# A selective scan whose tiles hold four states by 32 channels, with folded sums and the u products shared by two engines

**Profile.** One profiled execution on the slowest core, in us unless ns is written; L12 is line 12 of the kernel. 1 busy time (PEld: TensorE's weight loads), 2 busy tenths in 40 slices (PEclk: granted clock), 3 DMA queues, 4 the chain that ended last, 5 costly groups with the idle time before them and its releaser, 6 DMA issues.

```text
span 5134.7 us, 40898 instructions
## 1 busy us (share of the span) xinstructions
PE 4496.1 (88%) x11530; PEld 2188.3 (43%) x11530; DVE 4406.6 (86%) x5224; ACT 2516.7 (49%) x4119; POOL 2716.9 (53%) x1546
## 2 busy tenths in 40 slices
PE   6888888888999999999998999999899999987667
PEld 3333333334444444444444444444444444443455
DVE  3999999999999999999999999999998999999212
ACT  3555555555454555545455554445555444554121
POOL 1555555555555555555555555555555555555121
PEclk9999999999999999999999999999999999999777
DMA  3222222122223321222332122232222223321100
GB/s 131 91 91 89 90 90 82 72 83 86 97 108 118 117 100 73 93 97 108 117 116 93 73 101 97 108 117 116 89 87 90 97 108 117 117 89 40 53 17 21
DMA packets 110921, 472.12 MB, mean 92 GB/s; under 512 B 11467, under 2 KB 61653, under 8 KB 67174
## 3 DMA queue, kind: packets, MB, share of 16 engines
q1 hardware_dynamic: 110694, 469.52, 24.0%
HBM read 441.69 MB, written 27.79 MB: 91 GB/s over the span
## 4 chain that ended last, share of the span: by engine, by line
PE 55%; DVE 19%; issue 11%; ACT 9%; POOL 5%; DMA 1%; SPq 0%; DVEq 0%; POOLq 0%; ACTq 0%
PE y L968 19%; DVE h L774 15%; PE fb L877 8%; PE fb L868 6%; PE mb L955 5%; POOL p L629 4%; PE mb L925 3%; ACT da L520 3%; PE mb L892 2%; DVE u L762 2%; PE y L965 2%; PE fb L856 2%; PE fb L861 2%; PE mb L939 1%; ACT L453 1%
## 5 line engine op out<-in xcount | busy, mean ns | idle before, releaser
L629 POOL TENSOR_TENSOR p<-h,c_rows 128x1024 f32<-128x1024 f32 x1024 | 2409.9, 2356 | 1997.5 <-DVE h L774 1253.6
L774 DVE TENSOR_TENSOR_SCAN h<-da,state,u 128x512 f32<-128x512 f32 x2048 | 2599.8, 1270 | 83.3 <-ACT da L520 81.3
L968 PE MATMUL y<-p,ident 128*128 128x512 f32 x4104 | 2120.1, 645 | 354.8 <-POOL p L629 354.1
L762 DVE TENSOR_TENSOR u<-dtx_ps,b_rows 128x512 f32<-128x512 f32 x2048 | 1422.1, 696 | 64.6 <-DMA b_rows<-bc 4.8
L520 ACT ACTIVATE da<-dt,a_neg 128x512 f32<-128x512 f32 x2048 | 1382.1, 713 | 83.5 <-DVE h L774 82.0
L968 PEld LDWEIGHTS y<-p,ident 128*128 128x128 f32 x4104 | 801.0, 203 | 1355.8 <-issue 792.0
L484 ACT ACTIVATE state<-h,carry 128x4 f32<-128x4 f32 x512 | 152.3, 297 | 1097.4 <-DVE h L774 1097.3
L877 PE MATMUL fb<-x_t,fw 128*128 128x512 f32 x1024 | 520.1, 633 | 46.2 <-ACT zs L469 23.0
L868 PE MATMUL fb<-xi,fw 128*128 128x512 f32 x1024 | 460.9, 592 | 5.6 <-ACT xi L462 5.6
L877 PEld LDWEIGHTS fb<-x_t,fw 128*128 128x128 f32 x1024 | 210.9, 209 | 344.2 <-issue 284.6
L868 PEld LDWEIGHTS fb<-xi,fw 128*128 128x128 f32 x1024 | 193.8, 190 | 253.2 <-issue 242.9
(11 more groups left out here) (124 smaller groups left out, 2925.3 us busy)
## 6 DMA issues: line engine op xcount, KB each, us to landing
b_rows<-bc SPq DMA_DIRECT2D x128, 1024.0 KB, 4.7
c_rows<-bc SPq DMA_DIRECT2D x128, 1024.0 KB, 4.8
fw<-in_fw SPq DMA_DIRECT2D x33, 2048.0 KB, 8.6
wbuf<-in_w SPq DMA_DIRECT2D x49, 1152.0 KB, 7.2
x_t<-in_x_t SPq DMA_DIRECT2D x33, 512.0 KB, 3.8
part_b<-stage SPq DMA_DIRECT2D x68, 128.0 KB, 1.7
part_f<-stage SPq DMA_DIRECT2D x64, 128.0 KB, 1.7
large<-part_f SPq DMA_DIRECT2D x28, 256.0 KB, 5.0
```

What stands on the lines that cost most here:

```text
L629: nc.gpsimd.tensor_tensor(p[:, to:to + 2, :], h[:, at:at + 2, :], c_rows[:, n:n + 2, :], ALU.mult).then_inc(s_mul, 1)
L762: nc.vector.tensor_tensor(u[s % 2][:, :], dtx_ps[i % 2][:, :], b_rows[:, n, :], ALU.mult).then_inc(s_u, 1)
L774: nc.vector.tensor_tensor_scan(h[:, s % RING, :], da[:, at, :], u[s % 2][:, :], state[:, win.d, s:s + 1], ALU.mult, ALU.add).then_inc(s_sc ...
L968: mm = nc.tensor.matmul(y[i % 2][:, :], ident[:, :], p[:, 2 * (j % SUMS) + n, :], start=False, stop=(m == MS - 1 and n == 1))
```

**Timings so far.**

| what | value |
|---|---|
| median of 3 runs | 5138.0 us (5137.45 to 5142.14) |
| profiled execution | 5136.5 us, span 5134.7 us |
| TensorE matmul busy | 4496.1 us, 88% |
| VectorE busy | 4406.6 us, 86% |
| ScalarE busy | 2516.7 us, 49% |
| GpSimd busy | 2716.9 us, 53% |
| DMA | 472.12 MB, mean 92 GB/s |
| mean granted TensorE clock | 0.919 |

**Computes.**

```python
def step(h, ins):
    x_t, dt_t, B_t, C_t = ins
    dA = jnp.exp(dt_t[..., None] * A)
    h = dA * h + (dt_t * x_t)[..., None] * B_t[:, None, :]
    y = jnp.einsum('bdn,bn->bd', h, C_t)
    return (h, y)
...
dt = jax.nn.softplus(x_dbl[..., :DT_RANK] @ dt_W.T + dt_b)
A = -jnp.exp(A_log)
y = selective_scan(xc, dt, Bm, Cm, A, Dp)     # adds xc * Dp
y = y * jax.nn.silu(z)
```

**Patch.** A tile now holds four states by 32 channels instead of one state by 128 channels, so that a group of four steps covers 128 channels and four states. Then B and C are the same for all four steps of a group, and dt and dt * x differ. The change does this:

- B and C are loaded once per group of four states, each state's row to 32 partitions. dt and dt * x are stored to DRAM and loaded back, spread over the four strips of 32 partitions.
- u of two steps of a group is still computed on VectorE, from B that TensorE copies to PSUM; u of the other two is computed on GpSimd in one product. dA of the former goes to SBUF (3 buffers), of the latter to PSUM (2 buffers).
- GpSimd multiplies all four h of a group by C in one product.
- TensorE sums the four states and places the 32 channels with a 128x32 folding matrix, four matmuls a group, each to its own 32 partitions of y, which has one bank instead of two.
- The front of the next window takes other steps, and x for dt * x goes to PSUM through TensorE (w0 to w3).

```diff
-RING = 8
-SUMS = 2
-DA_RING = 6
+RING = 8
+P_GROUPS = 2
+U_RING = 2
+DA_VEC, DA_POOL = 3, 2
+SUB = P // 4
+def by_pool(s):
+    return s % 4 >= 2
...
 PE_SLOTS = table(
-    (0, "x0"), (2, "c0"), (12, "x1"), (14, "c1"), (16, "dt2"), (17, "dt3"), (18, "x2"), (20, "c2"),
-    (22, "x3"), (24, "c3"), (30, "xp"), (33, "dt0"), (34, "dt1"), (36, "z0"), (37, "z1"), (39, "z2"), (41, "z3"))
+    (0, "x0"), (3, "c0"), (5, "x1"), (8, "c1"), (10, "x2"), (13, "c2"), (15, "x3"), (18, "c3"), (23, "xp"),
+    (25, "dt0"), (26, "dt1"), (27, "dt2"), (28, "dt3"), (29, "w0"), (31, "w1"), (33, "w2"), (35, "w3"),
+    (37, "z0"), (38, "z1"), (39, "z2"), (40, "z3"))
...
+            def load_b(win):
+                sp.wait_ge(s_crow, win.at(s_crow, 16))
+                sp.wait_ge(s_scan, win.at(s_scan, STEPS, -1))
+                src = a["bc"][win.nd, 0:NST, :].rearrange("(k q) t -> k (q t)", k=4)
+                sp.dma_start(b_rows[:, win.nd, :, :].rearrange("p q t -> p (q t)"),
+                             src.unsqueeze(1).broadcast_to([4, SUB, 4 * T])).then_inc(s_b, 16)
...
+            def keep_dt(win, i):
+                sp.wait_ge(s_act, win.at(s_act, ACT_AT[f"L{i}"]))
+                sp.dma_start(a["dt_d"][win.nd, i].rearrange("r c t -> c r t"), dt[:, i, :]).then_inc(s_kept[i], 16)
...
# ScalarE, one step
-                    act.wait_ge(s_scan, win.at(s_scan, s - DA_RING + 1))
-                    at = (win.index * STEPS + s) % DA_RING
-                    nc.scalar.activation(da[:, at, :], dt[:, i, :], ACT.Exp,
+                    if by_pool(s):
+                        k = POOL_K[s]
+                        out = da_pool[k % DA_POOL][:, :]
+                        old, off = POOL_STEPS[k - DA_POOL], 0 if k >= DA_POOL else -1
+                    else:
+                        k = VEC_K[s]
+                        out = da_vec[:, (win.index * len(VEC_STEPS) + k) % DA_VEC, :]
+                        old, off = VEC_STEPS[k - DA_VEC], 0 if k >= DA_VEC else -1
+                    act.wait_ge(s_scan, win.at(s_scan, old + 1, off))
+                    nc.scalar.activation(out, dt_s[:, i % 2, s % 4, :], ACT.Exp,
                                          scale=a_neg[:, win.d, s:s + 1]).then_inc(s_exp, 1)
...
# GpSimd, after step 3 of a group: times_c of this group, times_b of the next but one
-                nc.gpsimd.tensor_tensor(p[:, to:to + 2, :], h[:, at:at + 2, :], c_rows[:, n:n + 2, :],
-                                        ALU.mult).then_inc(s_mul, 1)
+            def times_b(win, g, off):
...
+                freed = 4 * ((g - U_RING) % GROUPS) + 4
+                pool.wait_ge(s_scan, win.at(s_scan, freed, off if g >= U_RING else off - 1))
+                e = win.d if off == 0 else win.nd
+                nc.gpsimd.tensor_tensor(u_pool[:, at:at + 2, :], dtx_s[:, i % 2, 2:4, :],
+                                        b_rows[:, e, q:q + 1, :].broadcast_to([P, 2, T]), ALU.mult).then_inc(s_u, 1)
+
+            def times_c(win, g):
+                q = g % 4
+                pool.wait_ge(s_scan, win.at(s_scan, 4 * g + 4))
+                pool.wait_ge(s_sum, win.at(s_sum, g - P_GROUPS + 1))
...
+                nc.gpsimd.tensor_tensor(p[:, to:to + 4, :], h[:, at:at + 4, :],
+                                        c_rows[:, q:q + 1, :].broadcast_to([P, 4, T]), ALU.mult).then_inc(s_mul, 1)
...
# VectorE: x to dt * x, and the steps
-                nc.vector.tensor_tensor(dtx[:, i % 2, :], dt[:, i, :], xc[:, d, i, :], ALU.mult).then_inc(of_dve(name), 1)
+                nc.vector.tensor_tensor(dt[:, i, :], fb[:, :], dt[:, i, :], ALU.mult).then_inc(s_dve, 1)
...
-                nc.vector.tensor_tensor(u[s % 2][:, :], dtx_ps[i % 2][:, :], b_rows[:, n, :], ALU.mult).then_inc(s_u, 1)
+                nc.vector.tensor_tensor(u_vec[:, :], b_ps[s // 4 % 2][:, :], dtx_s[:, i % 2, s % 4, :],
+                                        ALU.mult).then_inc(s_u_vec, 1)
...
                 for s in range(STEPS):
-                    if s == 0:
+                    if not by_pool(s):
                         times_b(win, s)
-                    if s + 1 < STEPS:
-                        times_b(win, s + 1)
                     scan(win, s)
...
# TensorE
+            def b_to_psum(win, g, off):
...
+                nc.tensor.matmul(b_ps[g % 2][:, :], ident[:, :], b_rows[:, e, g % 4, :],
+                                 start=True, stop=True).then_inc(s_b_ps, 1)
...
-                for n in range(2):
-                    mm = nc.tensor.matmul(y[i % 2][:, :], ident[:, :], p[:, 2 * (j % SUMS) + n, :],
-                                          start=False, stop=(m == MS - 1 and n == 1))
+                for c in range(4):
+                    mm = nc.tensor.matmul(y[SUB * c:SUB * (c + 1), :], fold[:, :], p[:, 4 * (g % P_GROUPS) + c, :],
+                                          start=False, stop=(q == 3))
                 mm.then_inc(s_sum, 1)
```

More of the change, by code:

```diff
@@ L31 @@
 RING = 8
-SUMS = 2
-DA_RING = 6
+P_GROUPS = 2
[4 more added lines that the diff above has]
+    return s % 4 >= 2
+VEC_STEPS = [s for s in range(STEPS) if not by_pool(s)]
+POOL_STEPS = [s for s in range(STEPS) if by_pool(s)]
+VEC_K = {s: k for k, s in enumerate(VEC_STEPS)}
+POOL_K = {s: k for k, s in enumerate(POOL_STEPS)}
 def table(*entries):
@@ L59 @@
[L59 to L66, removed]
@@ L67 @@
-MOE_POOL = table((3, "a1"), (5, "a2"), (9, "e1"), (9, "r1"), (21, "p1"), (25, "p2"), (60, "e2"), (60, "r2"))
-OWN = ("dt2", "dt3", "L2", "L3", "Q1", "Q2", "Q3", "dx1", "dx2", "dx3")
+    (3, "hs0"), (8, "hl2"), (8, "hs1"), (13, "hl3"), (13, "hs2"), (18, "hs3"), (51, "hl0"), (51, "hl1"))
+MOE_PE = table((17, "tr"), (19, "lg"), *[(s, f"up{g}") for g, s in enumerate((21, 24, 27, 30, 32))], (34, "ct"),
+               *[(s, f"cb{g}") for g, s in enumerate((44, 46, 48, 50))], *[(53 + k, f"dn{k}") for k in range(5)])
@@ new lines @@
+MOE_ACT = table((22, "xt"), (26, "h0"), (26, "h1"), (29, "h2"), (29, "h3"), (30, "sp"), (32, "h4"), (32, "h5"),
+                (35, "h6"), (35, "h7"), (37, "h8"), (39, "ct"), (46, "SH"))
+MOE_DVE = table((9, "b0"), (9, "b1"), (9, "v0"), (9, "v1"), (13, "n0"), (13, "n1"), (21, "lg"), (22, "q1"),
+                (22, "q2"), (23, "q3"), (24, "q4"), (25, "q5"), (26, "q6"), (28, "q7"),
+                *[(s, f"m{g}") for g, s in enumerate((46, 48, 50, 52))], (60, "s2"),
+                (60, "b2"), (60, "b3"), (61, "v2"), (61, "v3"), (63, "n2"), (63, "n3"))
@@ L73, in places @@
+MOE_POOL = table((3, "a1"), (5, "a2"), (9, "e1"), (9, "r1"), (31, "p1"), (33, "p2"), (61, "e2"), (61, "r2"))
 def places(slots):
     names = [name for s in sorted(slots) for name in slots[s]]
-    late = [name for name in names if name in OWN]
-    soon = [name for name in names if name not in OWN]
-    return {name: k + 1 for part in (late, soon) for k, name in enumerate(part)}
+    return {name: k + 1 for k, name in enumerate(names)}
 PE_AT, ACT_AT, DVE_AT, POOL_AT = (places(x) for x in (PE_SLOTS, ACT_SLOTS, DVE_SLOTS, POOL_SLOTS))
@@ L112, in build @@
         ident = sb("ident", [P, P])
+        fold = sb("fold", [P, SUB])
         before = sb("before", [P, 2 * NEXP * NEXP])
@@ L124, in build @@
         dt = sb("dt", [P, NT, T])
[L125 to L129, removed]
+        b_rows = sb("b_rows", [P, 2, 4, T])
+        c_rows = sb("c_rows", [P, 4, T])
+        spread = sb("spread", [P, 2, 2, 4, T])
+        dt_s, dtx_s = spread[:, 0, :, :, :], spread[:, 1, :, :, :]
+        da_vec = sb("da_vec", [P, DA_VEC, T])
+        u_pool = sb("u_pool", [P, 2 * U_RING, T])
         h = sb("h", [P, RING, T])
-        p = sb("p", [P, 2 * SUMS, T])
+        p = sb("p", [P, 4 * P_GROUPS, T])
         state = sb("state", [P, 2, STEPS])
@@ L137, in bank @@
             return ctx.enter_context(nc.psum_tensor(name, [P, n * T], F32))
-        dtx_ps = [bank("dtx_ps0"), bank("dtx_ps1")]
-        u = [bank("u0"), bank("u1")]
-        y = [bank("y0"), bank("y1")]
+        b_ps = [bank("b_ps0"), bank("b_ps1")]
+        u_vec = bank("u_vec")
+        da_pool = [bank("da_pool0"), bank("da_pool1")]
+        y = bank("y")
         fb = bank("fb")
@@ L193, in build @@
         s_pe, s_act, s_dve, s_pool = sem("s_pe"), sem("s_act"), sem("s_dve"), sem("s_pool")
-        s_pe_own, s_act_own, s_dve_own = sem("s_pe_own"), sem("s_act_own"), sem("s_dve_own")
         s_xload, s_fw, s_crow = sem("s_xload"), sem("s_fw"), sem("s_crow")
-        s_b = [sem(f"s_b{k}") for k in range(4)]
-        s_c = [sem(f"s_c{k}") for k in range(4)]
+        s_b, s_b_ps = sem("s_b"), sem("s_b_ps")
+        s_c = [sem(f"s_c{q}") for q in range(4)]
+        s_kept = [sem(f"s_kept{i}") for i in range(NT)]
+        s_dt_s = [sem("s_dt_s0"), sem("s_dt_s1")]
+        s_dtx_s = [sem("s_dtx_s0"), sem("s_dtx_s1")]
         s_w1, s_w2l = sem("s_w1"), sem("s_w2l")
@@ L202, in build @@
         s_set_pe, s_set_act, s_set_dve, s_set_pool = (sem(f"s_set_{e}") for e in ("pe", "act", "dve", "pool"))
[L204 to L210, removed]
```

(160 more changed lines are left out.)

143 lines of the change are left out of this document (68 added, 75 removed), and 3 rows, old and new, of the table ACT_SLOTS.

**Outcome.** Slower: a run takes 21.8% more time than it did.

The changed kernel takes 6257.8 us (median of 4 runs, 6249.4 to 6263.3) against 5138.2 us: a ratio of 1.218, 95% interval 1.215 to 1.220. It is slower by 1120 us, where 4770 us was forecast.

What follows compares the result with a forecast made beforehand. GpSimd was to bound four steps at 7.1 us between other work, VectorE's 6.6 us elsewhere, against 7.6 before. 5138 - 430 + 60 gave about 4770 us, range 4550 to 5150.

Steps and rivals of the forecast that it cites:

- 430 us for VectorE's shorter steps: Over 512 groups, 0.5 to 1.0 us saved each, 256 to 510 us; 430 taken, with the shorter dt products.
- 60 us for a shorter ring of exponentials: Exponentials run four steps ahead instead of six while ScalarE waits for TensorE in order: about 2 us a window, 60 in all.
- VectorE, 6.6 us for four steps: On VectorE, four scans of 1.30 us and two u products of 0.70 make 6.6 us, against 7.6 before.
- GpSimd, 7.1 us for four steps and so the bound between other work: On GpSimd, a C product of 4.7 us and a u product of 2.36 bound four steps outside router and normalisation work.
- TensorE, named as the doubt: TensorE, busy 137.5 of 150 us, gets 18 us more matmuls a window; folds overlapping by half would return 29 us.
- The strongest way to slower: Folds don't overlap, TensorE's 155 us become the window, 32 windows 5 us longer make about 5300 us; slower overall 0.21.

**Why the prediction was wrong.**

The main cause of the measured 1120 us is the width of the new DMA transfers. Written with the four strips of 32 partitions as the outermost dimension in DRAM, they keep only about 4 of the 16 DMA engines busy. With the same bytes cut into transfers of 32 partitions, so that neither side has an outermost dimension of 4, the changed kernel takes 5224.9 us instead of 6257.8: 1033 us less. With its old B and C loads written the narrow way, the kernel before takes 6820 us instead of 5136. The DMA share is 0.25 in such stretches, at about 106 GB/s, against 0.85 and 350 GB/s with the old loads.

The forecast was 5138 us, less 430 us for VectorE's shorter steps, plus 60 us for a shorter ring of exponentials: about 4770 us. Point by point:

- **The DMA: the step that failed, by omission.** The sum has no term for the transfers. It puts them at nothing and gives no reason, though the change adds a store and a load of dt and dt * x for every tile (472 MB in all become 606 MB) and writes each with the four strips outermost. The transfers cost most of the time: 1033 of 1120 us. The low mean rate before, 92 GB/s, was no room for them, since they used a quarter of the engines. They also held up what stood behind them in SyncE's queue: the expert unit's fetch landed after 28.3 us instead of 5.8, GpSimd waited 614 us for it in all, and VectorE 595.5 us for the sum that GpSimd makes of it. With only the fetch put ahead of one spread load, 384 us came back and VectorE's wait for the spread loads rose from 118.5 to 237.9 us; with only the spread loads (dt and dt * x, read back) cut into strips, 863 us came back.
- **VectorE, 6.6 us for four steps: right.** In the run with the transfers cut an undisturbed group takes 6.49 us, from the start of its first u product to that of the next group:

```profile
2998.66 0.68 DVE L836 TENSOR_TENSOR u_vec<-b_ps,spread 128x512 f32<-128x512 f32 x1
...
3005.15 0.70 DVE L836 TENSOR_TENSOR u_vec<-b_ps,spread 128x512 f32<-128x512 f32 x1
```

  In that run VectorE's busy time is 413 us below that of the kernel before, near the 430 us of the forecast, but VectorE stands idle 504 us longer (1232 against 728).
- **GpSimd, 7.1 us for four steps and so the bound between other work: right in size** (4.52 + 2.36 = 6.9 us), but not the bound: with the transfers cut GpSimd waited 862 us for scans, and the scans 11.6 us for GpSimd's products.
- **TensorE, named as the doubt: what was feared did not happen.** The strongest way to slower was that the four fold matmuls of a group don't overlap and fill TensorE. They overlap almost fully. In the timeline of the changed kernel the eight records of four fold matmuls take 1.06 us, against 3.60 us for the eight records of four full matmuls before, both at a granted clock of 1.00:

```profile
3112.11 1.06 PE L1048 MATMUL y<-p,fold 128*32 128x512 f32 x8
```

  The Trainium skill, "TensorE: Matmul & The Clock Gate", Part 3, gives 2.38 times for three column tiles; here four give 3.4 times. TensorE's busy time fell from 4496.1 to 4259.5 us. Still, VectorE waits for TensorE where its results come late, as the last paragraph of this section says.
- **The exponentials, 60 us for a shorter ring: mis-sized.** The scans wait 406 us for them, 325 more than before. ScalarE, four steps ahead, did four softplus steps in a row, each after a round trip to TensorE. With the transfers cut and these four moved from one step of the window (30) to four (30, 32, 34 and 36) the kernel took 5028.7 us instead of 5224.9, 196 us less. The length of the ring itself was not changed in any run.
- **Not thought of:** VectorE's normalisations slow down from 0.55 to 2.98 us in the mean (57 and 329 us busy in all). In one window two of them took 4.59 and 2.43 us, and each ended just after a GpSimd product; these products are now longer. Moved to GpSimd they cost 76 us more instead of less, so what this is worth on the path stays open.

The changed kernel missed the forecast of 4770 us by 1488 us: 1033 for the width, a further 196 for the chain of softplus steps once the transfers were wide, and 259 us that no run here takes apart. With both repairs the kernel takes 5028.7 us, 109 us or 2.1% less than before, so that the change does gain, but less than a third of the 370 us that were forecast. In that run VectorE still waits for TensorE: 165.5 us for the x of dt * x, 137.5 us in the expert units and 58.3 us for B in PSUM; and its normalisations take 290 us instead of 57. TensorE's granted clock, 0.872 in the mean there against 0.919 before, may add to the first of these. These are candidates; none was tested.

**What to carry to other kernels.**

When a change adds transfers, read the outermost dimension of both sides before the byte count. A low mean DMA rate (92 GB/s here) was no proof of room, and a DMA share that stood at a quarter of the 16 engines with work queued was the sign of narrow transfers. Cutting each transfer into strips of 32 partitions costs four issues instead of one and was worth 1033 us here. A transfer that is late only for its own user can be moved, but the slow ones here also delayed the fetch behind them in their queue, from 5.8 to 28.3 us; so price the queue, not the transfer.

**What the hardware showed that was not expected.**

- Four matmuls of 32 output columns, each to its own 32 partitions of PSUM, ran in 1.06 us together, 3.4 times as fast as four of 128 columns.
- Two TENSOR_SCALARs of VectorE on 128x256, 0.41 us each when undisturbed, took 6.93 us beside GpSimd products of 4.50 and 2.39 us. VectorE's scans and its products with one operand in PSUM kept their 1.26 to 1.28 and 0.69 us.
- Behind two spread loads of 1 MB each, SyncE's DMA instructions themselves took 6.8 and 7.6 us instead of about 0.5.
- The mean granted TensorE clock fell from 0.919 to 0.79 in the changed kernel, in which TensorE stood idle more: in 6 us without matmuls, after 6 more without, it was 0.50, the lower of its two levels (1.2 of 2.4 GHz). It was 0.842 with the transfers cut and 0.872 with the softplus steps spread as well, so it rose as the waits went. With the transfers cut, the two records that copy B to PSUM took 2.08 us where the clock was 0.50 and 1.12 us where it was 1.00; what this costs in all no run shows.
